# Cross attention with alternating own and context calls, and maxima two calls ahead

## The chip, the cores and the metric

The kernel runs on one core of one Trainium2 chip. The time is the device time of one execution in microseconds; the kernel before took 3546.73 us as the median of three runs (3538.58 to 3547.42).

## The reference

Two decoder layers on x of 4 batches, 512 rows and 256 columns, in six stages: gated attention, context attention and experts in layer 0, self attention, cross attention and a quantized feed-forward network in layer 1. Only the cross attention stage is touched. It computes, for each batch:

```
q, k, v    = heads(ln(x) @ Wq + bq), heads(ln(x) @ Wk + bk), heads(ln(x) @ Wv + bv)
y          = softmax(causal(q k^T / 4)) v                 # "own": 512 keys
qc, kc, vc = heads(ln(x) @ Wcq + bcq), heads(ctx @ Wck + bck), heads(ctx @ Wcv + bcv)
y          = y + softmax(qc kc^T / 4) vc                  # "context": 1601 keys
x          = x + y @ Wp + bp
```

There are 16 heads of 16 columns; ctx has 1601 rows of 128 columns.

## The kernel before

The stage is written by hand, engine by engine, with semaphores. x stays on the chip all along. A batch is worked in eight calls, each of four heads of one kind: `own` (512 keys in 4 tiles, causal) or `con` (1601 keys in 13 tiles and 4 chunks). Queries and keys in full precision are split into three bf16 parts, stored to DRAM and loaded back stacked on the partitions (96 rows: six products of parts), so that one bf16 matmul gives a full product. Three more partitions hold the negated row maximum of each query, again in three parts, against rows of ones on the side of the keys.

A call does, for each key tile and each pair of heads: scores, transposed (keys on partitions, `pe_scores`, L1696, with a causal mask at L1701), into two of four PSUM banks; the exponential on ScalarE (L1903) from there into `at_pr`; and the sum over the keys with the values (`pe_values`, L1718) into bank 7. At its end ScalarE copies the sum to `at_yT` (L1886), TensorE transposes it (L1729) and VectorE divides it by the column of ones (L1834, L1836).

Three more banks, 4 to 6, form a ring for side work. The row maxima of the next call are made there: a matmul (L1665, own with a mask at L1668) and a reduction on VectorE (L1810), 16 for an own call, 64 for a context call. Then VectorE makes the three parts (`dve_turn`, the chain L1818 to L1827), TensorE turns them to rows (`pe_turn`, L1678) and ScalarE copies these into the queries (L1879), before the next call's scores can start. The other side work is that of `CrossPrep` for the next batch: transposes of the normed x, projections (L2256), pieces of the context's keys (L2262), values (L2266, L2271), evicted by VectorE. GpSimd (POOL) splits the results (L2329 to L2336), SyncE (SP) stores and loads them, in order, in one queue. A kind has two buffers of queries and keys, so group g goes to buffer g % 2.

The order of calls is own 0, own 1, con 0 to 3, own 2, own 3; `prep_at` says beside which call each step of the preparation lies. Three batches run in a loop on each engine and the fourth behind it. Between batches the first call's maxima are made, the output is transposed and multiplied with Wp (`Project`), and x is updated. `Batch` spreads the side work evenly over places 4 to 2 x steps - 10 of 2 x steps in a call. In the prologue SP stores both halves of the first batch before it loads anything.

Of the kernel before, what the change touches and what calls it, by code (L numbers as in the profile page):

```python
# [18 lines left out]
BF16 = mybir.dt.bfloat16  # L19
# [5 lines left out]
P = 128  # L25
# [2173 lines left out]
class CrossPrep:  # L2199

    TURN, QUERIES, CHUNKS = 2, 3, 4
    OWN_V, CON_V = TT // 2, -(-CT // 2)
    HALF = QUERIES + CHUNKS
    STEPS = TURN + 2 * HALF + OWN_V + CON_V
    VALUES = 2

    def __init__(self, nc, k, sb, sem, own, con):
        self.k, self.own, self.con = k, own, con
        self.ln = Norm(nc, k, sb, sem)
        self.w = sb("w", [P, KD, 4 * D])
        self.wc = sb("wc", [P, 2 * D])
        self.bcol = sb("bcol", [P, KD, 4])
        self.brow = sb("brow", [P, 2, D])
        self.cT = sb("cT", [P, LC])
        self.N = 3 * T + LC
        self.full = sb("full", [P, self.N])  # L2220
        self.parts = sb("parts", [P, 3, self.N], BF16)
        self.nv, self.ncv = sb("nv", [P, TT, D]), sb("ncv", [P, CT, D])
        self.s_w, self.s_c, self.s_split, self.s_values = (sem(x) for x in ("w", "c", "split", "values"))
        self.stored = [sem(f"stored{half}") for half in range(KD)]

    def values_of(self, kind, g):

        return (1 if kind is self.own else 2) + PRIMED if g == 0 else 0

    def step(self, u):  # L2230

        order = ([("turn", 0, h) for h in range(KD)]
                 + [("project", 0, a) for a in range(3)] + [("context", 0, a) for a in range(4)]
                 + [("value", 0, v) for v in range(self.OWN_V)] + [("context value", 0, v) for v in range(self.CON_V)]
                 + [("project", 1, a) for a in range(3)] + [("context", 1, a) for a in range(4)])
        return order[u]

    def load(self, sp, d):
        sp.dma_start(self.w[:], d["xa_w"].rearrange("(h p) n -> p h n", p=P)).then_inc(self.s_w, 16)
        sp.dma_start(self.wc[:], d["xa_wc"]).then_inc(self.s_w, 16)  # L2240
        sp.dma_start(self.bcol[:], d["xa_bcol"]).then_inc(self.s_w, 16)
        sp.dma_start(self.brow[:], d["xa_brow"]).then_inc(self.s_w, 16)
# [471 lines left out]
```

## Time and profile before

| | us |
|---|---|
| median of three runs | 3546.73 |
| the profiled execution, its own time | 3543.75 |
| its span | 3542.0 |
| cross attention stage, windows 2052.6 to 3379.4 | 1326.8 |
| TensorE busy in the whole span | 2867.7 |
| VectorE busy in the whole span | 1964.5 |
| ScalarE busy in the whole span | 1215.9 |

PE is TensorE's matmuls, DVE VectorE, ACT ScalarE, SPq SyncE's queue. Times in the timeline are counted from the start of the span. In brackets stands how long the engine was idle before an instruction and what released it; PEclk is the granted clock of TensorE as a share of 2.4 GHz. Ends of matmuls are modelled, so busy times of TensorE include some overlap.

### The profile page before, as it was taken

What the parts mean: (1) busy time and instruction counts of PE and PEld (TensorE: products, weight loads), DVE (VectorE), ACT (ScalarE), POOL (GpSimd) and SP (SyncE); (2) the same over time, 40 slices, a digit from 0 to 9 for tenths busy, and PEclk for the clock granted to TensorE, in tenths of its full rate; (3) what the DMA queues carried; (4) which work ended last, traced back from release to release, by engine and by line L of the source; (5) the groups of instructions that cost most, each with busy time, mean ns of one, the idle gap of its engine ahead of it and who ended that gap; (6) DMA issues with size and microseconds to landing.
All of it is one profiled execution on the core that took longest, in us unless ns stands there. A gap on an engine that the chain in (4) does not pass through costs nothing. (4 is left out here: it accounts for less than half of the span.)

```text
span 3542.0 us, 44726 instructions
## 1 busy us (share of the span) xinstructions
PE 2867.7 (81%) x14956; PEld 1644.7 (46%) x14956; DVE 1964.5 (55%) x3786; ACT 1215.9 (34%) x1990; POOL 423.6 (12%) x234
## 2 busy tenths in 40 slices
PE   5888888988796699935877846987979798988968
PEld 4666666666465588822323222333323333332336
DVE  5667666666455111144666525754766576476575
ACT  2233233233132122202344501554345344635720
POOL 0000000000111311113233052112022011200000
PEclk8999999999797799966889976999789889988979
DMA  1000000000205555421221124214030421222000
GB/s 41 14 12 16 13 11 16 13 12 8 82 1 101 171 187 185 155 74 54 54 62 31 49 75 102 51 33 102 19 74 11 101 49 34 67 43 37 1 26 24
DMA packets 158545, 196.02 MB, mean 55 GB/s; under 512 B 21340, under 2 KB 138728, under 8 KB 158376
## 3 DMA queue, kind: packets, MB, share of 16 engines
q1 hardware_dynamic: 154632, 183.57, 19.8%
q0 software_dynamic: 3744, 10.26, 0.8%
q8 instruction: 98, 1.61, 0.2%
q14 instruction: 71, 0.58, 0.1%
HBM read 140.36 MB, written 53.43 MB: 55 GB/s over the span
## 5 line engine op out<-in xcount | busy, mean ns | idle before, releaser
L1810 DVE TENSOR_REDUCE xa_at_part<-xa_bank 128x1 f32<-128x400 f32 (+5 forms) x1280 | 624.2, 550 | 212.7 <-PE xa_bank L1665 114.7
L1903 ACT ACTIVATE xa_at_pr<-xa_bank 128x1024 f32<-128x1024 f32 (+3 forms) x544 | 495.4, 948 | 522.1 <-PE xa_bank L1696 329.1
L1665 PE MATMUL xa_bank<-xa_con_k,xa_con_q 96*128 96x400 bf16 (+1 forms) x1024 | 336.1, 380 | 68.6 <-DMA xa_con_k<-con_k_parts 48.4
L1665 PEld LDWEIGHTS xa_bank<-xa_con_k,xa_con_q 96*128 96x128 bf16 x1024 | 93.2, 101 | 379.2 <-DVE xa_at_part L1810 281.0
L1696 PE MATMUL xa_bank<-xa_con_q,xa_con_k 99*128 99x512 bf16 (+1 forms) x832 | 250.2, 391 | 5.1 <-ACT xa_at_pr L1903 3.9
L1718 PE MATMUL xa_bank<-xa_at_pr,xa_con_V 128*32 128x512 f32 (+1 forms) x1664 | 232.4, 625 | 0.0
L1810 DVE TENSOR_REDUCE sa_at_part<-sa_bank 128x1 f32<-128x512 f32 x256 | 158.7, 681 | 46.2 <-PE sa_bank L1665 46.1
L1471 ACT ACTIVATE ex_hT<-ex_bank,ex_b 128x256 f32<-128x256 f32 x184 | 77.1, 470 | 306.0 <-PE ex_bank L1313 306.0
L411 PE MATMUL ga_bank<-ga_X,ga_kTn 128*128 128x256 f32 x768 | 175.3, 381 | 0.0
L1903 ACT ACTIVATE sa_at_pr<-sa_bank 128x1024 f32<-128x1024 f32 x128 | 125.3, 1023 | 136.0 <-PE sa_bank L1696 135.6
L1313 PE MATMUL ex_bank<-ex_xgT,ex_W 128*128 128x256 f32 x736 | 165.3, 383 | 0.9 <-DVE ex_xgT L1411 0.9
L1327 PE MATMUL ex_bank<-ex_W,ex_hT 128*128 128x256 f32 x736 | 162.7, 379 | 0.0
L411 PEld LDWEIGHTS ga_bank<-ga_X,ga_kTn 128*128 128x128 f32 x768 | 142.2, 190 | 23.5 <-issue 5.8
L1313 PEld LDWEIGHTS ex_bank<-ex_xgT,ex_W 128*128 128x128 f32 x736 | 141.6, 193 | 21.0 <-issue 1.2
L1327 PEld LDWEIGHTS ex_bank<-ex_W,ex_hT 128*128 128x128 f32 x736 | 138.1, 190 | 17.9
L2329 POOL TENSOR_TENSOR xa_parts<-xa_full,c_one 128x1536 bf16<-128x1536 f32 (+1 forms) x16 | 44.8, 2800 | 806.8 <-DVE xa_full L2286 796.2
L598 DVE TENSOR_TENSOR ga_Wm<-ga_bank,ga_Dm 128x1024 f32<-128x1024 f32 x96 | 117.6, 1225 | 35.9 <-PE ga_bank L411 34.0
L1665 PE MATMUL sa_bank<-sa_sa_k,sa_sa_q 96*128 96x512 bf16 x256 | 104.7, 450 | 40.4 <-DMA sa_sa_k<-sa_k_parts 22.8
L733 ACT ACTIVATE ga_sq<-ga_o 128x1024 f32<-128x1024 f32 x16 | 16.9, 1057 | 349.5 <-DVE ga_o L614 349.5
L510 DVE SCALAR_TENSOR_TENSOR ga_cv<-ga_bank,ga_taps,ga_cv 128x511 f32<-128x511 f32 (+2 forms) x192 | 134.1, 738 | 1.8
L843 POOL TENSOR_TENSOR ca_prod<-ca_xn,ca_ub 128x1024 f32<-128x1024 f32 x4 | 9.4, 2349 | 1009.8 <-DVE ca_qb L1024 922.1
L1696 PEld LDWEIGHTS xa_bank<-xa_con_q,xa_con_k 99*128 99x128 bf16 (+1 forms) x832 | 77.9, 101 | 93.2 <-ACT xa_at_pr L1903 26.4
(411 smaller groups left out, 4810.7 us busy)
## 6 DMA issues: line engine op xcount, KB each, us to landing
ex_W<-in_ex_w SPq DMA_DIRECT2D x46, 1024.0 KB, 5.4
con_k_parts<-xa_parts SPq DMA_DIRECT2D x24, 400.2 KB
xa_con_k<-con_k_parts SPq DMA_DIRECT2D x16, 600.4 KB, 10.0
ga_w<-in_ga_w SPq DMA_DIRECT2D x16, 448.0 KB
xa_con_k<-con_k_parts SPq DMA_DIRECT2D x16, 400.2 KB, 10.8
sa_q_parts<-sa_parts SPq DMA_DIRECT2D x48, 128.0 KB
sa_sa_q<-sa_q_parts SPq DMA_DIRECT2D x16, 384.0 KB, 3.9
own_q_parts<-xa_parts SPq DMA_DIRECT2D x48, 128.0 KB
```

The lines of the kernel that those rows point to most:

```text
L411: mm = pe.matmul(pair(cc)[:, q, c % 2], kTn[:, q, c, :], X[:, c], start=True, stop=True)
L510: ins = dve.scalar_tensor_tensor(cv[0:M, m, lag:], bank[0:M, m, 0:T - lag], taps[0:M, m, KW - 1 - lag:KW - lag], cv[0:M, m, lag:], ALU.mul ...
L598: dve.tensor_tensor(Wm[:, cc], pair(cc), Dm[:, cc], ALU.mult).then_inc(s_Wm, 1)
L1313: mm = pe.matmul(bank[:, f // 2, (f % 2) * GT:(f % 2 + 1) * GT], W1[u][:, h, f * P:(f + 1) * P], xgT[v][:, h, :], start=h == 0, stop=h == ...
L1327: mm = pe.matmul(bank[:, 4 + v, s * D:(s + 1) * D], hT[v][:, f, s * P:(s + 1) * P], W2[u][:, f, :], start=f == 0, stop=f == FT - 1)
L1471: act.activation(hT[i % 2][:, f, :], bank[:, f // 2, (f % 2) * GT:(f % 2 + 1) * GT], ACT.Relu, bias=b1[i % NB][:, f:f + 1]).then_inc(s_hr, 1)
L1665: mm = pe.matmul(dst[:, 0:N], c.kind.q[c.u][0:Heads.ROWS, h, t * P:(t + 1) * P], c.kind.k[c.u][0:Heads.ROWS, h, at:at + N], start=True, st ...
L1696: mm = pe.matmul(self.bank[0:kn, 2 * (pair % self.PAIRS) + a, 0:hi - lo], c.kind.k[c.u][0:Heads.FULL, 2 * pp + a, at:at + kn], c.kind.q[c. ...
L1718: mm = pe.matmul(self.bank[h * SH:(h + 1) * SH, 7, lo:hi], c.kind.V[0:kn, kt, 4 * c.g + h, :], self.pr[0:kn, pair % self.PROBS, h % 2, 0:h ...
L1810: dve.reduce_max(self.part[:, t, h, chunk:chunk + 1], self.bank[:, 4 + side % self.SIDES, 0:N], axis=AX).then_inc(self.side_free, 1)
L1903: act.activation(self.pr[0:kn, pair % self.PROBS, :, 0:hi - lo], self.bank[0:kn, r:r + 2, 0:hi - lo], ACT.Exp, scale=self.SCALE).then_inc( ...
L2329: pool.tensor_tensor(parts[:, 0, cols], full[:, cols], ones, ALU.mult).then_inc(self.s_split, 1)
```

## The change

The stage is written anew as one class, `Cross`; `CrossPrep` goes, and `Attention`, `Batch` and `Project` stay for self attention alone. Calls alternate: own 0, con 0, own 1, con 1 and so on, 32 in a row over all batches, with no loop. `plan` lists every job. Beside call n the maxima and the chain of call n + 2 are made, which is of the same kind; beside call 0 also those of call 1. The rows for call n + 1 are copied in slots 4 and 5 of call n. A call has three slots for each key tile: behind the first scores, behind the second, behind the values. Side jobs begin in slot 3 and end after three quarters of the rest. The preparation of the next batch lies in calls 0, 1, 3 and 7 of a batch, and the output product of batch b in call 1 of batch b + 1, in the ring, one bank at a time. All jobs that use a bank go through one ring of three banks in the order of the plan, each bank with a full and a free semaphore.

Turns, projections and pieces of context keys are now evicted by ScalarE with the bias; values are added to their bias by VectorE straight into `V`, without `nv`, `ncv` and the copies on ScalarE. VectorE splits the first projections of the first batch; the other splits stay on POOL, which also adds the output's bias to x. SP loads a call's keys as soon as the call four before has been scored; in the prologue the own half is stored and loaded first.

```diff
-class CrossPrep:
...
-        own = Heads(nc, sb, sem, "own", T, True)
-        con = Heads(nc, sb, sem, "con", LC, False)
-        prep = CrossPrep(nc, k, sb, sem, own, con)
...
-        calls = [(own, 0), (own, 1), (con, 0), (con, 1), (con, 2), (con, 3), (own, 2), (own, 3)]
-        counts = (0, 0, 5, 5, 5, prep.STEPS - 15, 0, 0)
-        prep_at = [range(sum(counts[:i]), sum(counts[:i + 1])) for i in range(len(calls))]
-        at = Attention(k, sb, sem, bank, calls, prep, prep_at)
...
-                with sp.Fori(0, B - 1) as b:
-
-                    sp.wait_ge(at.side_free, at.before(b))
-                    sp.dma_start(prep.cT[:], d["ctxT"][b + 1]).then_inc(prep.s_c, 16)
-                    sp.wait_ge(prep.stored[1], b * STORED + STORED)
-                    for i in (6, 7, 4):
-                        at.sp_load(sp, b, i)
-                    prep.store(sp, b + 1, 0)
-                    at.sp_load(sp, b, 5)
-
-
-                    prep.store(sp, b + 1, 1)
-                    for i in (0, 1, 2, 3):
-                        at.sp_load(sp, b, i, ahead=True)
-                sp.wait_ge(prep.stored[1], B * STORED)
-                for i in (6, 7, 4, 5):
-                    at.sp_load(sp, B - 1, i)
+                xa.sync(sp, d)
...
+        xa = Cross(nc, k, sb, ps, sem)
...
+class Cross:
+    RING = 3
+    CALLS = 2 * NG
+    SCALE = HD ** -0.5
+    RINGED = ("turn", "project", "context", "own V", "con V", "max", "row", "out", "yt", "proj")
...
+    def plan(self):
+        self.uses, self.job = 0, {}
+        self.start = self.enter(
+            [Job("stats", 0), Job("rstd", 0), Job("scale", 0)] + [Job("turn", 0, h) for h in range(KD)]
+            + [Job("project", 0, 0, a) for a in range(3)] + [Job("first split")]
+            + [Job("context", 0, 0, a) for a in range(4)] + [Job("own V", 0, v) for v in range(TT // 2)]
+            + self.maxima(0) + [Job("chain", 0)] + self.half_of(0, 1) + self.rows(0))
+        self.places = []
+        for n in range(B * self.CALLS):
+            slots = [[] for _ in range(3 * len(self.kind(n).tiles))]
+            b, m = divmod(n, self.CALLS)
+            last = b == B - 1
+            beside = []
+            if n == 0:
+                beside += self.maxima(1) + [Job("chain", 1)]
+            if n + 2 < B * self.CALLS:
+                beside += self.maxima(n + 2) + [Job("chain", n + 2)]
+            if n == 0:
+                beside[-9:-9] = self.rows(1)
+            extra = []
+            if m == 0:
+                extra += [Job("con V", b, v) for v in range(-(-CT // 2))]
+                if not last:
+                    extra += [Job("stats", b + 1), Job("rstd", b + 1)]
+            if m == 1 and not last:
+                extra += [Job("scale", b + 1)] + [Job("turn", b + 1, h) for h in range(KD)] + self.half_of(b + 1, 0)
+            if m == 1 and b:
+                extra = [Job("yt", b - 1, h) for h in range(KD)] + [Job("proj", b - 1, v) for v in range(2)] + extra
+            if m == 3 and not last:
+                extra += self.half_of(b + 1, 1)
+            if m == 7 and not last:
+                extra += [Job("own V", b + 1, v) for v in range(TT // 2)]
+            for at, job in enumerate(extra):
+                beside.insert((at + 1) * (len(beside) - at) // (len(extra) + 1) + at, job)
+            first = 3
+            for at, job in enumerate(beside):
+                slots[first + at * (len(slots) - first) * 3 // (4 * len(beside))].append(job)
+            if n:
+                slots[3].insert(0, Job("out", n - 1))
+                if m == 0:
+                    slots[3].insert(1, Job("y", b - 1))
+            if n and n + 1 < B * self.CALLS:
+                for at, job in enumerate(self.rows(n + 1)):
+                    slots[4 + at // 2].append(job)
+            self.places.append([self.enter(s) for s in slots])
+        self.end = self.enter([Job("out", B * self.CALLS - 1), Job("y", B - 1)]
+                              + [Job("yt", B - 1, h) for h in range(KD)] + [Job("proj", B - 1, v) for v in range(2)])
+    def half_of(self, b, half):
+        return [Job("project", b, half, a) for a in range(3)] + [Job("context", b, half, a) for a in range(4)]
+    def enter(self, jobs):
+        for job in jobs:
+            if job.what in self.RINGED:
+                job.bank, job.turn = self.uses % self.RING, self.uses // self.RING
+                self.uses += 1
+            self.job[(job.what,) + job.at] = job
+        return jobs
+    def wait_evicted(self, eng, *names):
+        turns = {}
+        for name in names:
+            job = self.job[name]
+            turns[job.bank] = max(turns.get(job.bank, 0), job.turn + 1)
+        for x in sorted(turns):
+            eng.wait_ge(self.ring_free[x], turns[x])
...
+    def store_half(self, sp, b, half):
+        sp.wait_ge(self.s_split, self.split_done(b, half, 0))
+        self.store(sp, b, half, self.own)
+        sp.wait_ge(self.s_split, self.split_done(b, half, 1))
+        self.store(sp, b, half, self.con)
+    def load(self, sp, n):
+        kind, g, u, b = self.kind(n), self.group(n), self.buffer(n), n // self.CALLS
+        if n >= 4:
+            sp.wait_ge(self.scored, self.pairs[n - 3])
+        sp.wait_ge(self.stored[kind][g // 2], (b + 1) * Split.STORES * 16)
+        Split.load_queries(sp, kind.dq, b, g, kind.q[u], kind.loaded[u])
+        Split.load_keys(sp, kind.dk, b, g, kind.k[u], kind.loaded[u])
+    def load_context(self, sp, b):
+        if b:
+            last = self.job[("con V", b - 1, -(-CT // 2) - 1)]
+            sp.wait_ge(self.ring_full[last.bank], last.turn + 1)
+        sp.dma_start(self.cT[:], self.ctxT[b]).then_inc(self.s_cT, 16)
+    def sync(self, sp, d):
...
+        sp.wait_ge(self.s_first, 4)
+        self.store(sp, 0, 0, self.own)
+        self.load(sp, 0)
+        sp.wait_ge(self.s_split, self.split_done(0, 0, 1))
+        self.store(sp, 0, 0, self.con)
+        self.load(sp, 1)
+        self.load(sp, 2)
+        self.load(sp, 3)
+        self.store_half(sp, 0, 1)
+        for b in range(B):
+            n = b * self.CALLS
+            if b < B - 1:
+                self.load_context(sp, b + 1)
+            self.load(sp, n + 4)
+            self.load(sp, n + 5)
+            if b < B - 1:
+                self.store_half(sp, b + 1, 0)
+            self.load(sp, n + 6)
+            self.load(sp, n + 7)
+            if b < B - 1:
+                self.store_half(sp, b + 1, 1)
+                for m in range(8, 12):
+                    self.load(sp, n + m)
...
+    def pe_scores(self, pe, n, kt, pp):
+        kind, u = self.kind(n), self.buffer(n)
+        at, kn = kind.tiles[kt]
+        lo, hi = self.span(n, kt)
+        pair = self.pairs[n] + 2 * kt + pp
+        if kt == 0 and pp == 0:
+            self.wait_evicted(pe, *(("row", n, h) for h in range(4)))
+        if pair >= 2:
+            pe.wait_ge(self.weighed, pair - 1)
...
+    def pe_values(self, pe, n, kt):
+        kind, g, b = self.kind(n), self.group(n), n // self.CALLS
+        _, kn = kind.tiles[kt]
+        lo, hi = self.span(n, kt)
+        if kt == 0 and n:
+            pe.wait_ge(self.s_yT, n)
+        if kt == 0 and g == 0:
+            if kind is self.own:
+                self.wait_evicted(pe, *(("own V", b, v) for v in range(TT // 2)))
+            else:
+                self.wait_evicted(pe, *(("con V", b, v) for v in range(-(-CT // 2))))
...
+    def tensor(self, pe):
+        pe.wait_ge(self.s_w, 64)
+        for job in self.start:
+            self.pe_job(pe, job)
+        pe.wait_ge(self.own.s_const, 4)
+        pe.wait_ge(self.con.s_const, 4)
+        for n, slots in enumerate(self.places):
+            for kt in range(len(slots) // 3):
+                self.pe_scores(pe, n, kt, 0)
+                for job in slots[3 * kt]:
+                    self.pe_job(pe, job)
+                self.pe_scores(pe, n, kt, 1)
+                for job in slots[3 * kt + 1]:
+                    self.pe_job(pe, job)
+                if kt:
+                    self.pe_values(pe, n, kt - 1)
+                elif n:
+                    self.pe_values(pe, n - 1, len(self.kind(n - 1).tiles) - 1)
+                for job in slots[3 * kt + 2]:
+                    self.pe_job(pe, job)
+        self.pe_values(pe, B * self.CALLS - 1, CT - 1)
+        for job in self.end:
+            self.pe_job(pe, job)
...
+            elif what == "own V":
+                b, v = job.at
+                dve.tensor_tensor(self.own.V[:, 2 * v:2 * v + 2, :, 0:HD],
+                                  src.rearrange("p (t h f) -> p t h f", t=2, f=HD),
+                                  bc(self.brow[:, 0].rearrange("p (h f) -> p h f", f=HD).unsqueeze(1), [P, 2, H, HD]),
...
+            if what == "project" or what == "context":
+                b, half, a = job.at
+                piece = what == "context"
+                if half == 0 and b:
+                    act.wait_ge(self.s_split, self.split_done(b - 1, 1, piece))
+                elif half == 1:
+                    if b == 0 and not piece:
+                        act.wait_ge(self.s_first, 4)
+                    else:
...
+            elif what == "project":
+                act.activation(self.full[:, a * T:(a + 1) * T], src, ACT.Identity,
+                               bias=self.bcol[:, half, a:a + 1]).then_inc(free, 1)
...
+    def scalar(self, act):
+        act.preload_act_table_set(EXP_LN)
+        act.wait_ge(self.s_w, 64)
+        for job in self.start:
+            self.act_job(act, job)
+        for n, slots in enumerate(self.places):
+            for kt in range(len(slots) // 3):
+                self.act_weigh(act, n, kt, 0)
+                for job in slots[3 * kt]:
+                    self.act_job(act, job)
+                self.act_weigh(act, n, kt, 1)
+                for job in slots[3 * kt + 1]:
+                    self.act_job(act, job)
+                if kt == 0 and n:
+                    self.act_sum(act, n - 1)
+                for job in slots[3 * kt + 2]:
+                    self.act_job(act, job)
+        self.act_sum(act, B * self.CALLS - 1)
+        for job in self.end:
+            self.act_job(act, job)
...
+    def pool_split(self, pool, b, half, piece):
...
+        if b or half:
+            for kind in ((self.own, self.con) if piece == 0 else (self.con,)):
+                pool.wait_ge(self.stored[kind][1 - half], (b + half) * Split.STORES * 16)
...
+    def pool_bias(self, pool, b):
+        x = self.k.x[:, b * TT:(b + 1) * TT, :]
+        pool.wait_ge(self.s_wp, 32)
+        pool.wait_ge(self.ln.s_xn, (b + 1) * TT)
+        pool.tensor_tensor(x, x, bc(self.bp[:].unsqueeze(1), [P, TT, D]), ALU.add).then_inc(self.s_bp, 1)
+    def gpsimd(self, pool):
+        self.own.clear(pool)
+        self.pool_split(pool, 0, 0, 1)
+        self.con.clear(pool)
+        self.pool_split(pool, 0, 1, 0)
+        self.pool_split(pool, 0, 1, 1)
+        self.pool_bias(pool, 0)
+        for b in range(1, B):
+            self.pool_split(pool, b, 0, 0)
+            self.pool_bias(pool, b)
+            self.pool_split(pool, b, 0, 1)
+            self.pool_split(pool, b, 1, 0)
+            self.pool_split(pool, b, 1, 1)
```

## Rows read from the trace of the kernel before

**Rows 1.** The page of the profile: its heading, span and instructions.
```profile
span 3542.0 us, 44726 instructions
```

**Rows 2.** Windows, prologue and first call: each engine's busy us, clock, DMA.
```profile
core 0: us, PE busy (x) PEld busy (x) DVE busy (x) ACT busy (x) POOL busy (x), PEclk, DMA share, GB/s
2052.60:2158.90 106.30, 38.30 (x138) 22.23 (x138) 29.20 (x68) 7.86 (x11) 65.22 (x24) 0.66 0.45 121
2158.90:2174.70 15.80, 14.38 (x116) 7.27 (x116) 7.68 (x21) 8.03 (x14) 0.00 (x0) 0.82 0.81 164
```

**Rows 3.** Windows of the last batch: context calls 0 and 1, tail.
```profile
3166.20:3208.80 42.60, 40.73 (x241) 12.81 (x240) 33.55 (x71) 28.25 (x32) 0.00 (x0) 1.00 0.09 19
3208.80:3260.20 51.40, 43.34 (x241) 13.37 (x240) 33.73 (x71) 28.36 (x32) 0.00 (x0) 0.90 0.18 32
...
3363.90:3379.40 15.50, 9.34 (x28) 7.07 (x28) 5.49 (x6) 0.01 (x1) 0.00 (x0) 0.67 0.00 0
```

**Rows 4.** Windows of the second batch, its eight calls in order, then its tail.
```profile
2463.50:2493.70 30.20, 19.47 (x131) 10.44 (x130) 10.69 (x31) 7.95 (x14) 0.00 (x0) 0.75 0.43 84
2493.70:2535.40 41.70, 38.27 (x146) 11.96 (x146) 34.09 (x75) 7.92 (x14) 0.00 (x0) 0.63 0.07 19
2535.40:2590.00 54.60, 48.53 (x259) 17.04 (x260) 42.18 (x76) 28.28 (x32) 11.52 (x4) 0.95 0.17 33
2590.00:2639.30 49.30, 47.48 (x258) 17.34 (x257) 36.93 (x76) 28.58 (x32) 11.96 (x4) 0.95 0.18 56
2639.30:2702.10 62.80, 48.67 (x265) 18.34 (x264) 37.18 (x76) 28.23 (x31) 0.00 (x0) 0.89 0.18 36
2702.10:2748.30 46.20, 42.82 (x239) 16.30 (x238) 19.55 (x33) 27.61 (x31) 21.34 (x8) 0.96 0.10 29
2748.30:2762.30 14.00, 12.47 (x121) 6.40 (x120) 8.33 (x23) 7.92 (x13) 2.18 (x1) 1.00 0.56 163
2762.30:2769.60 7.30, 6.68 (x64) 3.22 (x64) 0.68 (x2) 5.70 (x11) 0.00 (x0) 1.00 0.25 56
2769.60:2784.40 14.80, 9.99 (x62) 5.73 (x63) 11.62 (x26) 6.53 (x8) 0.00 (x0) 0.81 1.03 195
sum 320.90, PE 274.38 PEld 106.79 DVE 201.25 ACT 148.71 POOL 47.00; mean PE 30.49 PEld 11.87 DVE 22.36 ACT 16.52 POOL 5.22
```

**Rows 5.** Timeline of the last batch: six maxima, a context load, its first reader.
```profile
3190.05 2.98 DVE L1810 TENSOR_REDUCE xa_at_part<-xa_bank 128x1 f32<-128x401 f32 x6 [0.39 <-PE xa_bank L1665]
...
3204.59 0.31 SPq L1505 DMA_DIRECT2D xa_con_q<-con_q_parts  x1
...
3216.79 0.51 PE L1665 MATMUL xa_bank<-xa_con_k,xa_con_q 96*128 96x400 bf16 x1 [6.44 <-DMA xa_con_k<-con_k_parts]
```

**Rows 6.** Timeline of TensorE, first scores of the second batch.
```profile
2472.99 1.03 PE L1696 MATMUL xa_bank<-xa_own_q,xa_own_k 99*128 99x512 bf16 x2 [5.58 <-issue]
```

**Rows 7.** Groups by line and shape: exponential of two heads' scores.
```profile
L1903 ACT ACTIVATE xa_at_pr<-xa_bank 128x1024 f32<-128x1024 f32 x416 | 410.4, 1023 | 326.7 <-PE xa_bank L1696 313.7 <-PE xa_bank L1701 7.6
```

**Rows 8.** Timeline of TensorE in the prologue: four kinds of side job.
```profile
2072.70 2.85 PE L2262 MATMUL xa_bank<-xa_cT,xa_wc 128*128 128x400 f32 x8
2075.39 3.62 PE L2266 MATMUL xa_bank<-xa_w,xa_ln_xT 128*128 128x256 f32 x16
2078.84 5.78 PE L2271 MATMUL xa_bank<-xa_wc,xa_cT 128*128 128x256 f32 x26
2084.46 5.31 PE L2256 MATMUL xa_bank<-xa_ln_xT,xa_w 128*128 128x512 f32 x12
```

**Rows 9.** Timeline of the prologue: evictions, stores, the first maxima.
```profile
2072.91 3.33 DVE L2286 TENSOR_SCALAR xa_full<-xa_bank,xa_bcol 128x512 f32<-128x512 f32 x5 [0.97 <-PE xa_bank L2256]
2085.57 3.88 SPq L1496 DMA_DIRECT2D own_q_parts<-xa_parts  x6
...
2147.84 0.29 PE L1665 MATMUL xa_bank<-xa_own_k,xa_own_q 96*128 96x128 bf16 x1 [43.91 <-DMA xa_own_k<-own_k_parts]
2148.27 6.90 DVE L1810 TENSOR_REDUCE xa_at_part<-xa_bank 128x1 f32<-128x128 f32 x16 [43.67 <-PE xa_bank L1668]
```

More of the change, by code:

```diff
@@ L2407, in _ @@
-                sp.wait_ge(prep.stored[1], B * STORED)
-                for i in (6, 7, 4, 5):
-                    at.sp_load(sp, B - 1, i)
+                xa.sync(sp, d)
             @block.gpsimd
             def _(pool):
-                pool.sem_inc(prep.s_split, PRIMED)
-                own.clear(pool)
-                prep.pool(pool, 0, at.side_free, at.alone_done)
-                con.clear(pool)
-                with pool.Fori(0, B - 1) as b:
-                    prep.pool(pool, b + 1, at.side_free, at.done(b))
+                xa.gpsimd(pool)
@@ L2420, in _ @@
             @block.tensor
             def _(pe):
-                pe.wait_ge(prep.s_w, 64)
-                at.pe_prepare(pe, 0)
-                pe.wait_ge(own.s_const, 4)
-                pe.wait_ge(con.s_const, 4)
-                with pe.Fori(0, B - 1) as b:
-                    at.pe_batch(pe, b, at.before(b), at.with_prep, pr, own.y, s_y)
-                at.pe_batch(pe, B - 1, at.before(B - 1), at.alone, pr, own.y, s_y)
+                xa.tensor(pe)
             @block.vector
             def _(dve):
-                dve.sem_inc(pr.s_x, PRIMED)
@@ L2434, in _ @@
-                dve.wait_ge(prep.s_w, 64)
-                at.dve_prepare(dve, 0)
-                def add_kinds(dve):
-                    return dve.tensor_tensor(own.y[:], own.y[:], con.y[:], ALU.add)
-                with dve.Fori(0, B - 1) as b:
-                    at.dve_batch(dve, b, at.before(b), at.with_prep, pr, add_kinds, s_y)
-                at.dve_batch(dve, B - 1, at.before(B - 1), at.alone, pr, add_kinds, s_y)
+                xa.vector(dve)
             @block.scalar
             def _(act):
-                act.sem_inc(prep.s_values, PRIMED)
@@ L2447, in _ @@
-                act.preload_act_table_set(EXP_LN)
-                at.act_prepare(act, 0)
-                prep.act_values(act, 0, at.side_free, at.alone_done)
-                at.act_turn(act, 0, 0, prep.STEPS + at.calls[0].kind.NM)
-                with act.Fori(0, B - 1) as b:
-                    at.act_batch(act, b, at.before(b), at.with_prep)
-                    act.wait_ge(at.summed, b * at.NK + at.NK)
-                    prep.act_values(act, b + 1, at.side_free, at.done(b))
-                    at.act_turn(act, at.before(b), 0, at.with_prep.first0 + at.calls[0].kind.NM)
@@ L2456, in _ @@
-                at.act_batch(act, B - 1, at.before(B - 1), at.alone)
+                xa.scalar(act)
 def quantized_ffn(nc, k, d):
```

444 lines of the change are left out of this document (299 added, 145 removed).

## The prediction

> **What bounds the kernel now.** I read the page first for the span, 3542.0 us [rows 1], and then cut the cross-attention stage into its calls with the windows view, at the copies of each call's sum. The stage runs from 2052.6 to 3379.4, 1326.8 us [rows 2, 3], and only it changes. The reader is to see two things in its second batch [rows 4]. No engine is the bound throughout: the sum is 320.9 us with TensorE busy 274.38 and VectorE 201.25. And equal work takes unequal time: four context calls of 26 score tiles take 54.6, 49.3, 62.8 and 46.2 us, own calls 30.2, 41.7, 14.0 and 7.3.
>
> Three things explain the differences. An own call with 8 score tiles carries the 64 maxima of the first context call and takes 41.7 us, with TensorE at a granted clock of 0.63, mostly its lower level (1.2 GHz) [rows 4]. The key loads come too late: a context load issued from 3204.59 holds a matmul until 3216.79, 12.2 us, in the last 6.44 of which TensorE was idle; that is in a call of 51.4 us beside one of 42.6 with the same work [rows 3, 5]. And from one batch to the next TensorE stands: the first call takes 15.8 us in the first batch and 30.2 in the second, where a 5.58 us gap is put down to issue [rows 2, 4, 6]. The Trainium skill ("Runtime: NRT & Kernel Launch", Instruction fetch mechanics) says that a taken branch out of the fetched window stalls until its target is fetched; the gap agrees, and the new straight-line code would not meet it.
>
> **A context call in the new order.** Its side work is the 64 maxima of the next context call but one, in slots 3 to 29 of 39, so 9 of 13 key tiles carry it and 4 none. The nearest stretch: six maxima take VectorE 2.98 us with 0.39 of idle before them [rows 5], so 3.37 us for a key tile, 0.56 each, and VectorE sets the pace. At 7.2 per tile the 0.39 is spread wider: 7.2 x 0.497 + 0.39 = 3.97, 0.55 each, 35 us for 64. A tile without side work is two exponentials of 1.02 us [rows 7], about 2.0, so four take 8. The four rows of maxima are now written one call earlier, between the tiles, on ScalarE; I allow 1 us. Sum 44.0. The call of 42.6 us [rows 3] checks it: it spreads the maxima wider but pays some 3 us at its end, where the chain of the maxima, the rows and the next scores wait for one another. That wait goes in all calls, since the chain is now due a call earlier; what would be late next is the keys.
>
> **Extras.** Prices are from the prologue [rows 8]: a projection 5.31 / 3 = 1.77 us of TensorE, a piece of context keys 2.85 / 4 = 0.71, own values 3.62 / 2 = 1.81, context values 5.78 / 7 = 0.83. The output product is two jobs of the own values' form, 1.7 each, a transpose job about 0.65. Evictions move from VectorE (five in 3.33 us, 0.67 each [rows 9]) to ScalarE, which is busy 148.71 of 320.9 us [rows 4], so they lie beside other work; if that cover fails, a job costs up to twice its price. I count each extra at its TensorE time on top of 44.0, because TensorE too has little slack there. Call 1: two turns, three projections, four pieces, two output transposes, two products and the scaling of x (1.3) make 15.1, so 59.1. Call 3: 7.8, so 51.8. Call 5: 44.0. Call 7 with own values: 3.4, so 47.4. Together 202.3 us. The lower bound for an extra is nothing (it hides behind the pace of VectorE), the upper twice its price.
>
> **Own calls.** The nearest is the third own call, 14.0 us with 16 maxima [rows 4]. Without the end-of-call wait but with four context rows: 13.5. The first of a batch also carries seven context value jobs (0.83 each), the sum of the two outputs and the statistics, 8 us more: 21.5. Together 62.0, and a batch 264.3 against 320.9: 56.6 less, in two batches 113.
>
> **First and last batch, prologue.** Before, the first maximum waits until 2147.84 for the load of own keys, since stores of both halves come first, though the projections are evicted by 2076.2 [rows 9]; the first call starts at 2158.9 [rows 2]. New: VectorE splits by itself (four passes over 1536 columns, some 6 us by the 0.67 for 512), nine stores and four loads of the own kind follow (0.65 us of issue a store [rows 9], so 6; landing some 4 later; the load 5, an estimate between nothing and the 12.2 of a context load), so maxima from about 2098 to 2105 (16 in 6.9 us [rows 9]), the second half's seven jobs and the rows to 2121. POOL's clearing of the context buffers, which TensorE waits for, ends near 2102. Saved 38. Call 0 then carries 80 maxima, context values and rows, on VectorE alone 64 x 0.5 + 16 x 0.43 + 7 x 0.67 + 3 = 46.6, with its first tile and its end 52. First batch: 52 + 54.4 + 51.8 + 44 + 47.4 + 40.5 = 290.1 against 304.6: 14.5 saved. Last batch: 20 + 48.7 + 44 + 44 + 27 (a context call without maxima: 13 tiles of 2.0) + 35.5 and a tail of 13, where the old one has 15.5 [rows 3], make 232 against 274.1: 42 saved.
>
> **Sum.** 113 + 14.5 + 42 + 38 = 207 us. The profiled execution took 3543.75 us, span 3542.0; the median of the runs is 3546.73, 3.0 more. So 3336 on that execution's footing and 3339 us as a median.
>
> **Loads and queues.** SP issues in order, so a store that waits for POOL's split holds the loads behind it. Each store of a half stands after the load that the next context call but one needs, and before loads due a call later; the four passes over each of two pieces take POOL 11.52 and 11.96 us for each half [rows 4], 23.5 against calls of 50. A context load may start when the context call before last is scored, some 1.5 us before that call ends, and is due in slot 3 of the next context call: 13.5 + 2 + 1.5 = 17 us of cover against the 12.2 of a load alone [rows 5]. Beside stores it could be 17; I take 0, bounds 0 and 5 us in 15 calls. ScalarE waits for statistics only in order behind VectorE's queue; the exponentials behind it wait too, 1 or 2 us in three batches.
>
> **Rivals.**
> A, the forecast: maxima at VectorE's pace, extras at TensorE's price. 3339 us, own range 3305 to 3380. Chance 0.5.
> B, extras vanish into VectorE's pace. They are 34 us a batch; if 20 of it are hidden in three batches and the rest of the gap closes as well, 60 us more come off: 3280. For it: VectorE is free of the evictions. Against it: in the old stretches TensorE is busy 47.48 of 49.3 us [rows 4]. Chance 0.22.
> C, the three banks are too few once ScalarE empties some. A bank that waits for an exponential stops the use after next, and VectorE runs dry after two maxima, 1 us. There are some 14 such jobs a batch besides 32 rows; at 0.5 us each, half of that microsecond, 46 x 0.5 x 4 = 92 us come back: 3431. For it: strict order of the ring. Against it: evictions now are half as long. Chance 0.2.
> D, the clock. Here lies the other side. The own call with 64 maxima ran at 0.63 though TensorE was busy 38.27 of 41.7 us [rows 4]; the context call of 42.6 ran at 1.00 with 40.73 busy [rows 3]. If waiting for banks at the new density lets the clock fall towards its lower level, those 40.73 us grow by up to as much. It decides from 12.9 us more in each of 16 context calls, 207 us: 44 + 12.9 = 56.9, a clock of 40.73 / 56.9 = 0.72. At 0.70 a call takes 58.2 and the whole 227 us more than A: 3566. Chance 0.04. The Trainium skill ("TensorE: Matmul & The Clock Gate", A second HAM failure mode: psum-queue depth-cycling) tells of a kernel whose clock swings because it pauses while it cycles through banks; by that rule D is what would come, and the context calls at 0.89 to 1.00 do not bear it out.
> E, the gain is there but the prologue and the loads give nothing (loads 5 us late in 15 calls, first maxima no earlier): 207 - 75 - 38 = 94 saved, 3453. Chance 0.04.
>
> **Range and chances.** No less than 3270 (B with some more), no more than 3430 (C's centre). That leaves out half of C, D and E, 0.18, and a little of B. The bound for telling a change from none is 0.3%, 11 us; C and E lie far from it, so nearly all of D is slower: faster 0.95, same 0.01, slower 0.04.
>
> **What would show it.** Windows cut at the sums' copies: context calls of 44 without extras and 59 in call 1, own calls of 13 to 14; no DMA as what a maximum waits for; no issue gap between batches; first scores near 2121; clock above 0.9 throughout. The prediction is wrong if VectorE is idle more than 0.6 us for each key tile with side work (C), if a context call passes 57 us with a low clock (D), or if calls 3 and 5 take the same time (B).

## The result, and the profile after

The changed kernel takes 3383.32 us (median of four runs, 3381.38 to 3385.02) against 3545.97 (the kernel before, median of four runs, one more than in the table above), a ratio of 0.9545 with a 95% interval of 0.9529 to 0.9562. It is 163 us faster; 3339 us and 207 had been forecast. The forecast's direction, range and likeliest mechanism held. The gain was overrated by a quarter: 207 forecast, 163 measured.

The profiled execution took 3384.77 us, 159 less than the one before. The stage now ends at 3221.0 instead of 3379.4. Windows of the second batch, eight calls in order, cut where each call's sum is copied (about 3 us after the next call's first scores, as the last values now follow them). They answer to [rows 4]:

```profile
2422.80:2445.20 22.40, 17.91 (x136) 10.42 (x136) 15.32 (x40) 8.31 (x17) 0.00 (x0) 1.00 0.53 113
2445.20:2509.20 64.00, 59.37 (x298) 22.37 (x298) 42.51 (x77) 34.83 (x44) 22.04 (x8) 0.95 0.05 12
2509.20:2522.90 13.70, 11.62 (x110) 5.93 (x110) 8.41 (x23) 8.02 (x15) 3.78 (x2) 1.00 0.77 177
2522.90:2577.50 54.60, 51.17 (x266) 16.60 (x266) 38.55 (x71) 32.80 (x39) 23.51 (x8) 1.00 0.19 60
2577.50:2591.20 13.70, 11.61 (x110) 5.92 (x110) 8.41 (x23) 8.02 (x15) 0.02 (x1) 1.00 0.76 169
2591.20:2637.00 45.80, 42.84 (x246) 13.23 (x246) 33.36 (x71) 28.29 (x32) 0.00 (x0) 1.00 0.23 73
2637.00:2650.70 13.70, 11.61 (x110) 5.92 (x110) 8.41 (x23) 8.02 (x15) 0.00 (x0) 1.00 0.62 115
2650.70:2700.30 49.60, 46.53 (x262) 16.23 (x262) 34.76 (x73) 28.54 (x32) 0.00 (x0) 1.00 0.08 18
sum 277.50, PE 252.67 PEld 96.61 DVE 189.72 ACT 156.82 POOL 49.35; mean PE 31.58 PEld 12.08 DVE 23.72 ACT 19.60 POOL 6.17
```

A batch takes 277.5 us instead of 320.9. Every own call without extras takes 13.7, and the clock (the number before the last two) is 1.00 nearly everywhere; before, the own call with 64 maxima ran at 0.63 [rows 4]. TensorE is busy 252.67 us instead of 274.38 with as good as the same matmuls (1538 records against 1545), which fits the higher clock. Call 1 of the first batch has no output product beside it, call 1 of the last no preparation:

```profile
2176.70:2231.80 55.10, 51.70 (x274) 17.62 (x274) 41.26 (x75) 33.57 (x42) 24.54 (x9) 1.00 0.08 17
...
3001.30:3051.80 50.50, 47.45 (x270) 17.10 (x270) 34.76 (x73) 29.67 (x34) 0.00 (x0) 1.00 0.08 17
```

The timeline of the second batch's third context call shows the packing. Two packed tiles, the last maximum, ScalarE beside it, and VectorE's next instruction:

```profile
2620.46 3.46 DVE L2807 TENSOR_REDUCE xa_part<-xa_bank 128x1 f32<-128x400 f32 x7 [0.26 <-PE xa_bank L2644]
...
2624.19 3.46 DVE L2807 TENSOR_REDUCE xa_part<-xa_bank 128x1 f32<-128x400 f32 x7 [0.27 <-PE xa_bank L2644]
...
2624.79 1.02 ACT L2893 ACTIVATE xa_pr<-xa_bank 128x1024 f32<-128x1024 f32 x1 [1.79 <-PE xa_bank L2705]
...
2626.11 1.02 ACT L2893 ACTIVATE xa_pr<-xa_bank 128x1024 f32<-128x1024 f32 x1 [0.30 <-PE xa_bank L2705]
...
2627.92 0.58 DVE L2807 TENSOR_REDUCE xa_part<-xa_bank 128x1 f32<-128x401 f32 x1 [0.27 <-PE xa_bank L2644]
...
2628.35 3.90 ACT L2893 ACTIVATE xa_pr<-xa_bank 128x1024 f32<-128x1024 f32 x4 [1.21 <-PE xa_bank L2705]
...
2632.54 4.02 ACT L2893 ACTIVATE xa_pr<-xa_bank 65x1024 f32<-65x1024 f32 x4 [0.28 <-PE xa_bank L2705]
...
2637.79 0.26 DVE L2828 RECIPROCAL xa_rec<-xa_bank 128x16 f32<-128x16 f32 x1 [8.07 <-PE xa_bank L2656]
```

Seven maxima take 3.46 us with 0.27 of idle, 3.73 a tile: VectorE sets the pace while ScalarE waits some 2 us a tile (1.79 and 0.30 in the second one shown). From 2629.7, after the chain, VectorE is idle for 8.07 us while ScalarE works almost without a pause. Each of the two engines is the limit for a part of the call and idle in the other.

### The profile page after: what moved, and what is told of

Read it like the earlier page. It is cut to its first block and busy times, and to the rows that moved or that the text cites. A ratio compares the mean times of both kernels' runs of the same rounds, so it can differ in the third digit from the quotient of the medians.

```text
span 3383.1 us, 41211 instructions
## 1 busy us (share of the span) xinstructions
PE 2800.8 (83%) x14956; PEld 1609.4 (48%) x14956; DVE 1925.4 (57%) x3722; ACT 1248.3 (37%) x2050; POOL 423.5 (13%) x234
## 5 line engine op out<-in xcount | busy, mean ns | idle before, releaser
L2807 DVE TENSOR_REDUCE xa_part<-xa_bank 128x1 f32<-128x400 f32 (+5 forms) x1280 | 626.1, 550 | 181.9 <-PE xa_bank L2644 132.4
L2893 ACT ACTIVATE xa_pr<-xa_bank 128x1024 f32<-128x1024 f32 (+4 forms) x544 | 502.8, 948 | 358.3 <-PE xa_bank L2705 247.9
L2644 PE MATMUL xa_bank<-xa_con_k,xa_con_q 96*128 96x400 bf16 (+1 forms) x1024 | 307.1, 346 | 36.5 <-DVE xa_own_y L2830 6.6
L2705 PE MATMUL xa_bank<-xa_con_q,xa_con_k 99*128 99x512 bf16 (+1 forms) x832 | 241.7, 382 | 8.3 <-ACT xa_pr L2893 7.0
L2728 PE MATMUL xa_bank<-xa_pr,xa_con_V 128*32 128x512 f32 (+1 forms) x1664 | 225.3, 611 | 0.6 <-ACT xa_pr L2893 0.6
L356 PE MATMUL ga_bank<-ga_xT,ga_w 128*128 (+3 forms) x256 | 121.3, 616 | 0.8 <-DVE ga_small L522 0.8
```

The costliest lines, as they stand in the source:

```text
L356: mm = pe.matmul(bank[0:M, m, :], w[:, h, m * P:m * P + M], xT[:, h, bass.ds(b * T, T)], start=h == 0, stop=h == KD - 1)
L2644: mm = pe.matmul(dst[:, 0:N], kind.q[u][0:Heads.ROWS, h, t * P:(t + 1) * P], kind.k[u][0:Heads.ROWS, h, at:at + N], start=True, stop=True)
L2705: mm = pe.matmul(self.bank[0:kn, 2 * (pair % 2) + a, 0:hi - lo], kind.k[u][0:Heads.FULL, 2 * pp + a, at:at + kn], kind.q[u][0:Heads.FULL, ...
L2728: mm = pe.matmul(self.bank[h * SH:(h + 1) * SH, 7, lo:hi], kind.V[0:kn, kt, 4 * g + h, :], self.pr[0:kn, (pair + h // 2) % 4, h % 2, 0:hi ...
L2807: dve.reduce_max(self.part[:, t, h, chunk:chunk + 1], src[:, 0:N], axis=AX).then_inc(free, 1)
L2893: act.activation(self.pr[0:kn, pair % 4, :, 0:hi - lo], self.bank[0:kn, r:r + 2, 0:hi - lo], ACT.Exp, scale=self.SCALE).then_inc(self.weig ...
```

## The experiments

Each experiment makes one edit to the changed kernel, but for the last row. Context call: the time between the copies of the sums for calls 5 of the middle batches (64 maxima, no extras). Calls 1 and 3 are those of the second batch. Ratios are to the kernel before, timed in the same session.

| kernel | median us | ratio (95%) | context call | call 1 | call 3 | own call |
|---|---|---|---|---|---|---|
| changed | 3383.3 | 0.9545 (0.9529 to 0.9562) | 45.9 | 64.0 | 54.6 | 13.7 |
| side work over the whole call | 3328.2 | 0.9396 (0.9379 to 0.9413) | 41.8 | 60.3 | 49.7 | 13.2 to 15.0 |
| over seven eighths | 3345.5 | 0.9449 (0.9425 to 0.9473) | 43.2 to 44.3 | 61.4 | 52.3 | 13.6 |
| whole in context calls alone | 3340.1 | 0.9435 (0.9416 to 0.9455) | 41.8 | 59.2 | 49.7 | 13.6 to 17.5 |
| half maxima | 3285.6 | 0.9280 (0.9258 to 0.9301) | 40.4 | 58.8 | 51.2 | 13.2 |
| rows left out | 3340.2 | 0.9434 (0.9409 to 0.9460) | 44.0 | 62.0 | 52.5 | 12.0 |
| rows apart | 3384.0 | 0.9556 (0.9538 to 0.9575) | 45.6 | 63.9 | 54.8 | 13.5 |
| VectorE evicts | 3391.9 | 0.9579 (0.9562 to 0.9596) | 45.9 | 64.9 | 55.8 | 13.6 |
| two banks | 3590.4 | 1.0141 (1.0117 to 1.0165) | 54.0 | 78.5 | 67.2 | 16.1 |
| loads a call later | 3496.6 | 0.9876 (0.9855 to 0.9897) | 53.8 | 68.7 | 63.6 | 13.8 |
| before, loops written out | 3532.0 | 0.9977 (0.9967 to 0.9987) | not cut | not cut | not cut | not cut |

**Side work over the whole call.**

```diff
-                slots[first + at * (len(slots) - first) * 3 // (4 * len(beside))].append(job)
+                slots[first + at * (len(slots) - first) // len(beside)].append(job)
```

> The changed kernel with its side jobs spread over all slots from 3 to the last instead of three quarters of them. Theory V (in the packed tiles VectorE sets the pace and the last four tiles of a context call leave it idle): 5.4 maxima a tile cost 5.4 x 0.50 + 0.27 = 2.95 us, 12 such tiles, one bare tile of 2.0 and 1.5 for the rows make 39, so the context call without extras falls from 45.8 to 39 to 41 us and the kernel from 3383 to 3295 to 3320. Theory T (TensorE is the limit, 42.8 busy of 45.8 us): at most 3 us a call, 3340 or more. Theory L (packing is needed so that chains, splits and loads are in time): new waits for DMA or for the chain, no gain or a loss.

It gave 3328 us and a call of 41.8, between the two theories' 39 to 41 and 43, a little nearer to theory V. A tile holds 5 or 6 maxima, and the idle time before them is 0.26 to 0.39 us. The timeline, same engines as above:

```profile
2592.19 2.98 DVE L2807 TENSOR_REDUCE xa_part<-xa_bank 128x1 f32<-128x400 f32 x6 [0.39 <-PE xa_bank L2644]
...
2595.43 2.50 DVE L2807 TENSOR_REDUCE xa_part<-xa_bank 128x1 f32<-128x400 f32 x5 [0.26 <-PE xa_bank L2644]
```

Hardly anything came late: the only wait for DMA in this stage after the first call took 3.6 us (theory L falls). So packing into three quarters costs 4.1 us in a plain context call and 55 in the kernel. Three quarters leave the last three tiles of a context call without side jobs; seven eighths leave the last one and most of the one before:

```diff
-                slots[first + at * (len(slots) - first) * 3 // (4 * len(beside))].append(job)
+                slots[first + at * (len(slots) - first) * 7 // (8 * len(beside))].append(job)
```

> The changed kernel with side jobs over seven eighths of the slots, between three quarters (3383 us, context call 45.8) and the whole (3328 us, 41.8). If a bare tile costs the difference between its 2.0 us and the pace of VectorE, the gain is linear in the bare tiles: about 3355, call 43.8. If the last tile is the one that hurts (chain and splits come together there), it is as fast as the whole-call kernel or faster, 3325 or less.

It gave 3345 us and a call of 43.2 (44.3 in the second batch, where the clock was 0.96). That is about two thirds of the way to the whole call, nearer to the linear theory (3355, 43.8) than to the other (3325): the packing costs something for each bare tile and not in the last one alone.

**Half the maxima.** Each reduction reads half of its columns, so its result is the maximum of that half.

```diff
-                dve.reduce_max(self.part[:, t, h, chunk:chunk + 1], src[:, 0:N], axis=AX).then_inc(free, 1)
+                dve.reduce_max(self.part[:, t, h, chunk:chunk + 1], src[:, 0:N // 2], axis=AX).then_inc(free, 1)
```

> The changed kernel with every reduction over half of its columns only, so the maxima are not those of the whole row: VectorE's 0.50 us a maximum falls to about 0.29, TensorE's work stays. Theory V (VectorE sets the pace in packed tiles): a packed tile falls from 3.73 us to TensorE's 3.1, 9 of them take 5 to 6 us off a context call, so 45.8 to about 40, and the kernel to some 3290. Theory T (TensorE or the waits between it and ScalarE set it): under 1.5 us a call, 3360.

Call 40.4, kernel 3286; a packed tile takes 3.17 us instead of 3.73. So VectorE's pace is the limit of the packed tiles. But calls 1 and 3 still cost 18.4 and 10.8 us more than the plain call, as much as in the changed kernel or more (18.2 and 8.8; the clock of call 3 was 0.97 here and 1.00 there). Extras are not paid in VectorE's time.

**Who evicts, and how many banks.** Projections and pieces of context keys back on VectorE (the projections shown; the pieces and the waits move likewise):

```diff
-                act.activation(self.full[:, a * T:(a + 1) * T], src, ACT.Identity,
-                               bias=self.bcol[:, half, a:a + 1]).then_inc(free, 1)
+                dve.tensor_scalar(self.full[:, a * T:(a + 1) * T], src, self.bcol[:, half, a:a + 1],
+                                  None, ALU.add).then_inc(free, 1)
```

> The changed kernel with projections and pieces of context keys evicted by VectorE, as before the change, the other jobs as they are. There are 14 such jobs in a batch, 56 in all. Theory V: VectorE is the pace, so each costs it 0.67 us more, less the wait of the ring for ScalarE that goes away (up to 0.5 each): between 0 and 37 us more, 3385 to 3420. Theory C (ring waits for ScalarE cost more than VectorE's time): faster, 3365 to 3380, calls 1 and 3 shorter than 64.0 and 54.6 us.

The result is 0.3% slower than the changed kernel by the ratios, at the edge of their intervals; in the traces, calls 1 and 3 of the first batch, all at a clock of 1.00, are 1.3 and 1.2 us longer. So ScalarE is the better evictor, but by 0.2 us a job, though each frees VectorE for 0.67. What eats the rest was not separated; the wait of the ring for ScalarE is one candidate.

```diff
-    RING = 3
+    RING = 2
```

> The changed kernel with a ring of two banks instead of three. If waiting for ring banks is a main cost already (rival C of the prediction), losing a bank costs a lot: VectorE runs dry after one maximum whenever TensorE is at values or ScalarE holds a bank; each tile's 0.27 us of VectorE idle time grows by about 0.5 in each of 9 packed tiles, so 4 to 5 us a context call, 70 us and more, 3455. If three banks have slack (theory V, pace of VectorE alone), under 20 us, 3400.

With two banks the kernel is slower than the one before, 3590 us, and a context call takes 54.0 (the clock falls too, to 0.91 to 0.97 in the context calls of the second batch). The loss, 207 us, is three times what I expected: the third bank is worth more than the whole change. It doesn't follow that a fourth would gain as much; all eight banks are used, and it was not tried.

**The rows.** Apart in four slots, or left out from the fifth call on, where the rows of the first four are read again:

```diff
-                    slots[4 + at // 2].append(job)
+                    slots[4 + at].append(job)
```

```diff
-            if n and n + 1 < B * self.CALLS:
+            if n and n + 1 < 4:
...
-            self.wait_evicted(pe, *(("row", n, h) for h in range(4)))
+            self.wait_evicted(pe, *(("row", n % 4, h) for h in range(4)))
```

> The changed kernel with the four jobs that copy rows of maxima in four slots (4 to 7) instead of two each in slots 4 and 5. In the trace of the changed kernel VectorE is idle 1.22 and 0.80 us more than usual in that tile, since two banks of three wait for ScalarE at once. If that is the ring, 1 to 1.5 us come off each of 30 calls: 3340 to 3355. If the time is ScalarE's own (four copies of 0.51 us beside two exponentials), nothing changes: 3380.

> The changed kernel, rows of maxima written for the first four calls only; later calls use the rows that lie in their buffers, so their exponentials are taken against other maxima. This leaves out 16 matmuls, four copies of 0.51 us on ScalarE and four turns of the ring a call. I allowed 1 us a call for them. If that was the mis-sized term, the context call of 45.8 us falls by 2.5 to 3 us to about 43 and the kernel to 3383 - 28 x 2.7 = 3307. If they lie beside other work, by 1 us or less, 3355 or more.

Apart they cost the same (0.9556 against 0.9545), so crowding of the ring in that tile is not the cause. Left out, 1.8 us come off a context call and 1.6 off an own call, 43 us in all, between the two expectations. The 1 us I allowed was too little. With both edits together (whole call, rows apart) it was as with the first alone:

> Both edits together: side jobs over the whole call and rows of maxima in four slots. The whole-call kernel took 3328 us with context calls of 41.8. If the rows' price is of the ring, another 0.5 to 1 us a call: 3300 to 3315; if not, 3328.

It gave 3330.6 us, 0.9408 (0.9392 to 0.9425).

**The early loads.**

```diff
-            sp.wait_ge(self.scored, self.pairs[n - 3])
+            sp.wait_ge(self.scored, self.pairs[n - 2])
```

> The changed kernel with every load after the eighth started one call later (once call n - 3 has been scored, not n - 4). It prices the early loads. Own call 13.7 us no longer covers a context load: it starts about when the context call begins whose side work reads it, 12 us of load against 2 + of cover, so TensorE waits some 9 to 10 us in each of 13 context calls, 120 us, 3500. If loads had been hidden anyway (the gain has another cause), under 20 us.

3497 us, 113 more. Among the waits of the stage after the first call there now are these, where the changed kernel has no wait for DMA at all (PEld is TensorE's weight load; us in total, times, longest):

```profile
PEld xa_bank L2644 <- DMA xa_con_k<-con_k_parts: 105.8, 14, 8.1
PEld xa_bank L2644 <- DMA xa_own_k<-own_k_parts: 13.4, 14, 1.4
```

So the maxima of 14 context calls wait 7.6 us each, and the clock is only 0.89 to 0.95 in the context calls after the first, but for the last. Started in time, the load is hidden by the own call between two context calls. Without this cover 113 of the 163 us are gone. The order of calls was not tried apart from the start of the loads, nor was the chain that is due a call earlier, so how the rest divides stays open.

**The jump of the loop**, by itself in the kernel before:

```diff
-                with pe.Fori(0, B - 1) as b:
+                for b in range(B - 1):
```

and the same on the other four engines.

> The kernel before, with the three loop passes of its cross attention written out in a straight line on every engine; nothing else changed. If the gap between batches is the loop's jump (5.6 to 7.2 us idle put down to issue on TensorE, 7.1 on VectorE before the statistics, then ScalarE late by as much), the first calls of batches 1 and 2 fall from 30.2 and 30.9 us to about 16 to 20, so 22 to 28 us less, ratio 0.992 to 0.994. If the gap has another cause (statistics and the norm before the first exponential), nothing: ratio 1.000.

From the last sum of one batch to the first of the next it took 37.6 and 36.7 us instead of 45.1 in both batches, 16 us less, but the kernel lost only 8 (0.9977). TensorE's idle 5.58 us are 1.48 now, and what stays is the chain of work: product, addition to x, statistics, logarithm, first exponential. In the traces the calls behind the first of these three batches take 6.5 us more than before, which is most of the rest; why is not shown. My reading of the gap as the jump was half right.

**Own calls behind calls 1 and 3.** In the whole-call kernel they are longer, 14.7 and 15.0 us against 13.2 and in the first batch 18.2. Two runs look for the cause. The first is the changed kernel with three quarters in own calls and the whole of context calls, the second the whole-call kernel with other forms for two copies:

```diff
-                slots[first + at * (len(slots) - first) * 3 // (4 * len(beside))].append(job)
+                part = 4 if n % 2 else 3
+                slots[first + at * (len(slots) - first) * part // (4 * len(beside))].append(job)
```

> The changed kernel with side jobs over the whole context call and over three quarters of an own call. Own calls behind calls 1 and 3 took 14.7 to 18.2 us in the whole-call kernel instead of 13.6. If their own packing did that, they return to 13.6 and the kernel to about 3318. If it is what reaches them from the context call before (a chain's copy that takes VectorE 3.1 us beside a split on POOL), they stay at 15 and the kernel at 3328.

```diff
-        dve.tensor_copy(self.m3[:, :, 0], self.mx[:]).then_inc(self.s_link, 1)
+        dve.reduce_max(self.m3[:, :, 0], self.mx[:].unsqueeze(2), axis=AX).then_inc(self.s_link, 1)
...
-        dve.tensor_copy(self.m3[:, :, 1], self.rest[:]).then_inc(self.s_link, 1)
+        dve.reduce_max(self.m3[:, :, 1], self.rest[:].unsqueeze(2), axis=AX).then_inc(self.s_link, 1)
```

> The whole-call kernel with the two copies in the chain of maxima written as a reduction over one element, the same result on the same engine. In the whole-call kernel such a copy of 16 columns takes 0.18 us alone and up to 3.1 us beside a split on POOL. If the copy waits for POOL, reductions of 0.2 us take its place, own calls behind calls 1 and 3 fall from 15 to 13.5 and the kernel by 8 to 15 us, 3315. If every VectorE instruction is held there, nothing changes: 3328.

With three quarters in own calls they were still long (16.5 and 17.5) and the kernel was 12 us slower than the whole-call one, so their packing is not it. The timeline of the whole-call kernel, at the end of its call 1, shows what may reach them:

```profile
2497.04 3.26 POOL L2939 TENSOR_TENSOR xa_full<-xa_full,xa_parts 128x1601 f32<-128x1601 f32 x1
...
2497.25 3.10 DVE L2770 CAST xa_m<-xa_rest 128x16 bf16<-128x16 f32 x1
```

A copy of 16 columns ends with POOL's split, 3.10 us later. With the copies as reductions of one element, min, median and max in ns of the chain's four last instructions over 32 calls are:

```profile
L2766 DVE TENSOR_REDUCE xa_m<-xa_mx x32: 181/182/184, 2097.8 to 3106.8; 128x16 bf16<-128x16 f32 x32
L2768 DVE TENSOR_TENSOR xa_rest<-xa_mx,xa_m x32: 174/176/2853, 2098.1 to 3107.1; 128x16 f32<-128x16 f32 x32
L2770 DVE TENSOR_REDUCE xa_m<-xa_rest x32: 181/182/183, 2098.3 to 3107.3; 128x16 bf16<-128x16 f32 x32
L2772 DVE TENSOR_TENSOR xa_m<-xa_rest,xa_m x32: 185/186/3071, 2098.5 to 3107.5; 128x16 bf16<-128x16 f32 x32
```

The reductions are never held, but the next instruction with two tensor inputs is, so the kernel is as fast as without the edit: 3325.4 us, 0.9397 (0.9376 to 0.9418). That fits the hold as the cause of the longer own calls, and so does the own call behind call 5, beside whose chain POOL splits nothing and which takes 13.2; but no run took the hold away, so the cause is not shown. This kernel, the whole-call kernel and the one with rows apart as well are the fastest that do all the work and can't be told apart; all three beat the changed kernel.

## Why the prediction was right, and where its sizes were off

**Keys and queues: right.** No wait for DMA after the first call, as forecast with bounds 0 and 5 us.

**Prologue: right, and 7 us early.** First scores at 2114.2, forecast 2121. The own keys' load is what the first maximum waits for, until 2096.87 (forecast 2098):

```profile
2096.87 0.29 PE L2644 MATMUL xa_bank<-xa_own_k,xa_own_q 96*128 96x128 bf16 x1 [20.18 <-DMA xa_own_k<-own_k_parts]
...
2114.24 0.94 PE L2705 MATMUL xa_bank<-xa_own_q,xa_own_k 99*128 99x512 bf16 x2 [1.17 <-ACT xa_own_q L2880]
```

Call 0, forecast to end at 2173, did so within a microsecond (the next call's first scores start at 2173.7). That is luck: it started 7 us early and took 59.4 us for the forecast 52. Its clock was 0.72, for which the forecast had no term; no run separates this from other causes.

**Own calls: right.** 13.7 and 22.4 in the second batch against 13.5 and 21.5.

**The plain context call: the mis-sized term.** 44.0 forecast, 45.8 measured. The sum had 35 us for nine packed tiles, 8 for four bare ones and 1 for the rows. Eight of the packed tiles took 3.5 to 4.0 us, mostly 3.73, a little less than the forecast 3.9. The bare tiles took 8.6. What was mis-sized is the second tile, which also holds the rows for the next call and the division of the sum of the call before. ScalarE's exponentials start it at 2591.03 and the next one at 2598.48, and VectorE waits 1.22 and 0.80 us in it:

```profile
2591.03 1.04 ACT L2893 ACTIVATE xa_pr<-xa_bank 128x1024 f32<-128x1024 f32 x1
...
2596.24 1.54 DVE L2807 TENSOR_REDUCE xa_part<-xa_bank 128x1 f32<-128x400 f32 x3 [1.22 <-PE xa_bank L2644]
...
2598.48 1.94 ACT L2893 ACTIVATE xa_pr<-xa_bank 128x1024 f32<-128x1024 f32 x2
```

That is 7.45 us, where the sum has 4.9 (a packed tile and 1 for the rows). The rows are 1.8 of it, as leaving them out shows. Without them this tile and the next still take 1.6 us more than two packed ones; the transpose and the division of the last sum lie there, for which the sum had no term, but no run left them out.

**Extras: TensorE's price, and a lower clock.** Forecast 15.1, 7.8 and 3.4 us in calls 1, 3 and 7; measured in the second batch 18.2, 8.8 and 3.8. A part is a slip: the prices that the forecast lists add up to 15.5, 8.2 and 3.6. TensorE is busy 16.5, 8.3 and 3.7 us longer in these windows than in call 5, so nearly all of each extra is TensorE's time, as forecast. That they are not VectorE's time is shown by the half maxima, where calls 1 and 3 were not cheaper; Rival B falls with the same run. In call 1 some 2 us are the clock, 0.95 there: in the whole-call kernel with reductions for copies the same call took 60.3 us at a clock of 0.94 in the second batch and 58.2 at 1.00 in the third. The parts were not too dear by themselves. In the first batch the preparation without the output product cost 9.2 us (10.4 forecast), in the last the product alone 4.6 (4.7 forecast), both at 1.00.

Of the 49 us that the profiled execution took over the 3336 forecast for it, the plain call's 1.9 in 15 calls make 28, the extras 10 in all, the first calls of the later batches 4. The rest is in own calls and the tail; prologue and call 0 cancel.

**Rival C** was the nearest of the others. By the forecast's own sign, VectorE idle for more than 0.6 us in each key tile with side work, it fails: 0.27 in the packed tiles, and more only in the one with the rows. A lost bank costs 207 us, so the ring does matter, but with three banks, moving the evictions back made calls 1 and 3 longer and not shorter, and moving the rows apart changed nothing. What the forecast held against C was wrong too: evictions are not half as long, ScalarE takes 0.69 us for 512 columns and VectorE took 0.67.

**Rival D** is refuted: the clock is 0.95 to 1.00 in every context call of the second batch. The Trainium skill's rule that the prediction set beside it ("TensorE: Matmul & The Clock Gate", A second HAM failure mode: psum-queue depth-cycling) finds no case with three banks in the ring. With two, where a context call waits longer, the clock was 0.91 to 0.97, which agrees with its direction. **E** is refuted with prologue and loads.

**What the packing does** was in the forecast as eight microseconds of bare tiles but not as a question: I checked 44.0 against a call of 42.6 that spread its maxima wider but paid some 3 us at its end, and read the difference as the price of that end. Without the old end, the wider spread gives 41.8 and the packed one 45.8: the check hid a cost of 4 us a call.

## What to carry to other kernels

Where two engines share a call, spread the slower one's side work over all of it: packed, it sets the pace in one part and idles in the other. Start a load as soon as its buffer is free; here a start one call later cost 113 us, as the short call between two long ones no longer covered it. Price side work by the engine that makes it, read the granted clock of its call, and give a term to everything that shares the tile in which one call's end meets the next.

## What the runs showed of the hardware

A VectorE copy or two-input operation on SBUF of 16 columns, 0.18 us alone, takes up to 3.2 us in the changed kernel while POOL works on a split of 1536 or 1601 f32 columns; a reduction to bf16 of the same 16 columns does not (at most 0.184 us in 64). In the prologue a copy of 1536 columns takes 3.56 us beside POOL where its twin took 0.96 alone, and a POOL instruction that mostly takes 2.85 takes 4.24 beside VectorE's next one:

```profile
2071.36 0.96 DVE L2777 CAST xa_parts<-xa_full 128x1536 bf16<-128x1536 f32 x1 [10.46 <-ACT xa_full L2872]
...
2074.15 3.56 DVE L2781 CAST xa_parts<-xa_full 128x1536 bf16<-128x1536 f32 x1
...
2077.74 4.64 DVE L2783 TENSOR_TENSOR xa_parts<-xa_full,xa_parts 128x1536 bf16<-128x1536 f32 x1
...
2080.85 4.24 POOL L2941 TENSOR_TENSOR xa_parts<-xa_full,c_one 128x1601 bf16<-128x1601 f32 x1
```

The Trainium skill ("VectorE: DVE Perf Modes", Two Vector instructions with no wait between them) names a second SBUF read interface, shared with GpSimd, for VectorE operations with two SBUF inputs or in a 2-port mode. That two-input operations were held here and reductions with one input were not agrees with it; no run shows in which mode the copies ran.
